# Inner stage of a Mamba layer for one block alone, the other blocks' projections as pieces of the scan stage

## The diff under test

`l1_inner` now works for block 0 alone: statistics and norm of its 4 tiles first, four projections, one convolution on TensorE and three on VectorE, the rows and the step size of this block. It also turns the other blocks' normalised rows into `hT`, makes the diagonals of all 16 taps, stores `xs` and `ssm` of block 0, and issues the first fetches of states and rows. The z projections of block 0 leave it as well. In `l1_blocks` a table `HEAD` says which pieces a slot makes: `z` gate projection, `x` projection, `c` convolution (all on TensorE, with diagonals), `r` rows, `s` the step's column, `d` the spread step. The softplus of a block is made on GpSimd with its `Exp` and `Ln` on ScalarE and a reciprocal on VectorE. The additions of `out_b` and `m_beta` on GpSimd move into slots 0 to 15. Expert weights are fetched in slots 14 to 21 and 24 to 31. The variance of the norms uses `bn_aggr` in place of five small operations, the logits are copied out by ScalarE, and their normalisation is three slots later and has two operations fewer. Buffers are laid out anew so that the early pieces share room with expert weights fetched later.

```diff
 def l1_inner(nc, c):
         @block.gpsimd
         def _(e):
+            e.memset(c.xm[:, :, :, :], 0.0).then_inc(cleared, 1)
+            clear_spent(e, spent)
...
         @block.tensor
+            turn(0)
+            for q in range(DC):
+                for j in range(CJ):
+                    m = e.matmul(in_ps[q][:, :], c.w_x[:, j, q * P:(q + 1) * P], c.hT[:, j, 0:BT],
+                                 start=(j == 0), stop=(j == CJ - 1))
+                m.then_inc(x_t, 1)
...
+            for i in range(1, BLOCKS):
+                turn(i)
...
         @block.vector
-            for h in range(BLOCKS - 1):
-                convolve(h + 1)
+            first, others = list(range(KT_)), list(range(KT_, TILES))
+            statistics(first)
+            normalised(first, 1)
+            statistics(others)
+            taps_of(ON_V)
+            for q in range(ON_V):
+                convolve(q)
+            normalised(others, 2)
...
+            for i in range(1, BLOCKS):
                 for j in range(CJ):
+                    e.wait_ge(turned, i * CJ + j + 1)
+                    e.tensor_copy(c.hT[:, j, i * BT:(i + 1) * BT], turn_banks[(i - 1) * CJ + j][:, :]).then_inc(moved, 1)
...
+HEAD = [["z00", "z01"], ["z02", "z03"], ["x10", "x11", "x12"], ["x13", "c10"], ["c11", "z10"], ["c12", "z11"], ["c13", "z12"],
+        ["r10", "z13", "s10"], ["x20", "x21", "x22"], ["x23", "c20"], ["c21", "z20"], ["c22", "d10", "z21"], ["c23", "z22"],
+        ["r20", "z23", "s20"], ["x30", "x31", "x32"], ["x33", "c30"], ["c31", "z30"], ["c32", "d20", "z31"], ["c33"],
+        ["r30", "z32", "s30"], ["z33"], [], [], ["d30"]]
...
 def l1_blocks(nc, c):
+            def head(n):
+                kind, i, q = tasks[n]
+                to = task_bank(n)
+                if before(n) >= 0:
+                    e.wait_ge(*head_kept.at("done", before(n)))
+                if kind in "zx":
+                    w = c.w_z if kind == "z" else c.w_x
+                    for j in range(CJ):
+                        m = e.matmul(to, w[:, j, q * P:(q + 1) * P], c.hT[:, j, i * BT:(i + 1) * BT],
+                                     start=(j == 0), stop=(j == CJ - 1))
+                if kind == "c":
+                    e.wait_ge(*head_kept.at("done", task_at["x", i, q]))
+                    for k in range(TAPS):
+                        m = e.matmul(to, c.diag[:, q * TAPS + k, :], c.xm[:, q, :, k:k + T],
+                                     start=(k == 0), stop=(k == TAPS - 1))
...
-                for n in gates_of(s):
-                    gate(n)
+                for n in head_of(s):
+                    head(n)
                 if 1 <= s <= N:
                     sums(s - 1)
...
         @block.scalar
-                for n in gates_of(s):
-                    silu(n)
+                for n in head_of(s):
+                    keep_head(n)
+                if soft_of(s, 1):
+                    soft_exp(soft_of(s, 1))
+                if soft_of(s, 2):
+                    soft_log(soft_of(s, 2))
...
         @block.gpsimd
+                if s < BLOCKS:
+                    residual(s)
+                if s in (4, 6, 11, 15):
+                    shift((4, 6, 11, 15).index(s))
...
         @block.sync
-                if 8 <= s < 8 + 2 * E:
-                    fetch_weight(s - 8)
+                if 14 <= s < 14 + E:
+                    fetch_weight(s - 14)
+                if 24 <= s < 24 + E:
+                    fetch_weight(s - 24 + E)
```

More of the change, by code:

```diff
@@ L2257, in l1_inner @@
 def l1_inner(nc, c):
+    spent = SPENT[:]
+    SPENT.clear()
     with ExitStack() as ctx:
         sb, ps, sem = tensors(nc, ctx, "mi")
[L2263 to L2269, removed]
@@ L2279, in l1_inner @@
[L2279 to L2285, removed]
@@ L2286, in l1_inner @@
[L2286 to L2290, removed]
+        lx = Moments(sb, "lx", TILES)
@@ new lines, in l1_inner @@
+        xn_ps = [ps(f"xn_ps{j}") for j in range(CJ)]
+        in_ps = [ps(f"in_ps{q}") for q in range(DC)]
+        conv_ps, row_ps = ps("conv_ps"), ps("row_ps")
+        acc = [sb(f"acc{u}", [P, BT]) for u in range(ON_V)]
+        lg, na, ez, wz, lz, dz, mz, step = (sb(f"dt_{k}", [P, KT_]) for k in
+                                            ("lg", "na", "ez", "wz", "lz", "dz", "mz", "step"))
+        loaded, cleared, made, ready = sem("loaded"), sem("cleared"), sem("made"), sem("ready")
+        x_out, ssm_out = sem("x_out"), sem("ssm_out")
@@ L2291, in l1_inner @@
         block = ctx.enter_context(nc.Block())
+        taps = c.vec["conv_w"]
+        bias = c.vec["in_b"]
+        turn_banks = xn_ps + in_ps
         @block.sync
         def _(e):
[L2295 to L2300, removed]
@@ L2311, in _ @@
[L2311 to L2316, removed]
+            e.dma_start(c.w_x, c.d["l1_w_in"][:, :, 0:DI]).then_inc(loaded, 16)
+            e.dma_start(c.w_rows, c.d["l1_w_x"]).then_inc(loaded, 16)
+            e.dma_start(c.w_z, c.d["l1_w_in"][:, :, DI:2 * DI]).then_inc(loaded, 16)
+            e.wait_ge(silus, DC)
@@ new lines, in _ @@
+            for j in range(4):
+                e.dma_start(c.d["xs"][0, :, :, j, :].rearrange("q r t -> r q t"), c.xc[T * j:T * j + T, :, :]).then_inc(x_out, 16)
+            e.wait_ge(x_out, 4 * 16)
+            fetch_states(e, c, 0)
+            e.wait_ge(rows_kept, 1)
+            e.dma_start(c.d["ssm"][:, 0:BT], c.ssm[0:2 * NS, :]).then_inc(ssm_out, 16)
+            e.wait_ge(ssm_out, 16)
+            replicate_rows(e, c, 0)
+            for u in range(1, RING):
+                fetch_states(e, c, u)
@@ L2318, in _ @@
+            e.wait_ge(loaded, 3 * 16)
         @block.gpsimd
         def _(e):
[L2320 to L2328, removed]
+            e.memset(c.xm[:, :, :, :], 0.0).then_inc(cleared, 1)
@@ L2381, in _, with turn @@
[L2381 to L2384, removed]
-            for h in range(BLOCKS - 1):
-                project(h + 1)
-                rows(h)
-                turn_step(h)
-                convolve(h + 1)
[L2390 to L2398, removed]
+            def turn(i):
+                e.wait_ge(normed, (i + 1) * KT_)
+                for j in range(CJ):
+                    if i == 1:
+                        e.wait_ge(kept_rows, CJ)
+                    elif i:
+                        e.wait_ge(xs, DC)
+                    to = turn_banks[(max(i - 1, 0)) * CJ + j]
+                    for k in range(KT_):
+                        t = e.transpose(to[:, k * P:(k + 1) * P], c.xn[:, i * KT_ + k, j * P:(j + 1) * P], c.ident[:, :])
+                    t.then_inc(turned, 1)
@@ new lines, in _ @@
+            m.then_inc(conv_t, 1)
+            for q in range(DC):
+                at = (ON_V, 0, 1, 2)[q]
+                e.wait_ge(silus, q + 1)
+                m = e.matmul(row_ps[0:NR, :], c.w_rows[:, at, :], c.xc[:, at, :], start=(q == 0), stop=(q == DC - 1))
+            m.then_inc(rows_t, 1)
+            e.wait_ge(rows_kept, 1)
+            for k in range(KT_):
+                m = e.matmul(conv_ps[:, k:k + 1], c.ssm[2 * NS:NR, k * P:(k + 1) * P], c.ones[2 * NS:NR, 0:1],
+                             start=True, stop=True)
@@ L2400, in _ @@
+            m.then_inc(lg_t, 1)
+            for i in range(1, BLOCKS):
+                turn(i)
+            e.wait_ge(stepped, 1)
+            for k in range(KT_):
+                m = e.matmul(row_ps[:, k * P:(k + 1) * P], step[:, k:k + 1].broadcast_to([P, P]), c.ident[:, :],
+                             start=True, stop=True)
+            m.then_inc(spread, 1)
         @block.vector
         def _(e):
-            N.start(e)
-            CV.start(e)
-            D.start(e)
-            e.memset(xm[:, :, :, :], 0.0).then_inc(made, 1)
@@ new lines, in normalised, with taps_of @@
+            def normalised(tiles, n):
+                e.wait_ge(std, n)
+                at = slice(tiles[0], tiles[-1] + 1)
+                e.reciprocal(lx.rstd[:, at], lx.std[:, at]).then_inc(*own())
+                e.wait_ge(*own.now())
+                for k in tiles:
+                    e.tensor_scalar(c.xn[:, k, :], c.X[:, k, :], lx.both[:, k, 0:1], lx.rstd[:, k:k + 1],
+                                    ALU.subtract, ALU.mult).then_inc(normed, 1)
+            def taps_of(q):
+                for k in range(TAPS):
+                    at = q * TAPS + k
+                    e.tensor_scalar(c.diag[:, at, :], c.ident, taps[:, at:at + 1], None, ALU.mult).then_inc(diag_made, 1)
@@ new lines, in convolve @@
+            def convolve(q):
+                e.wait_ge(xs, q + 1)
+                a = by_batch(acc[q][:, :])
+                for k in range(TAPS):
+                    x = c.xm[:, q, :, k:k + T]
+                    w = taps[:, q * TAPS + k:q * TAPS + k + 1]
+                    if k == 0:
+                        e.tensor_scalar(a, x, w, None, ALU.mult).then_inc(*own())
+                    else:
+                        e.wait_ge(*own.now())
```

(45 more changed lines are left out.)

519 lines of the change are left out of this document (284 added, 235 removed).

## What the kernel has to compute

```python
xz = x @ in_proj_w.T + in_proj_b                 # x: normalised rows, 256 -> 2 * 512
x_main, z = jnp.split(xz, 2, axis=-1)
xc = conv_general_dilated(x_main, conv_w, ...)   # causal, 4 taps, per channel, within 32 steps
xc = silu(xc + conv_b)
ssm = xc @ x_proj_w.T + x_proj_b                 # 512 -> 16 + 16 + 1
B_param, C_param, delta = ssm[..., :16], ssm[..., 16:32], softplus(ssm[..., -1:])
# scan over time: h = exp(A * dt) * h + dt * B_t * x_t ; y = sum(h * C_t) + D * x_t
y = (y * silu(z)) @ out_proj_w.T + out_proj_b
# residual, layernorm, and a mixture of 8 experts (256 -> 512 -> 256) over every row
```

## Baseline

| | |
|---|---|
| median of 3 runs | 1777.63 us |
| profiled execution | 1769.4 us, span 1767.4 us |
| TensorE (PE) busy | 1357.9 us (77%) |
| VectorE (DVE) busy | 1268.6 us (72%) |
| ScalarE (ACT) busy | 1043.7 us (59%) |
| GpSimd (POOL) busy | 764.0 us (43%) |
| mean granted TensorE clock | 0.868 of full |

### Profiler output for the unedited kernel

One profiled execution on the slowest core, in us unless ns is written; L12 is line 12 of the kernel. 1 busy time (PEld: TensorE's weight loads), 2 busy tenths in 40 slices (PEclk: granted clock), 3 DMA queues, 4 the chain that ended last, 5 costly groups with the idle time before them and its releaser, 6 DMA issues. The chain is left out here.

```text
span 1767.4 us, 33624 instructions
## 1 busy us (share of the span) xinstructions
PE 1357.9 (77%) x12612; PEld 770.4 (44%) x12612; DVE 1268.6 (72%) x2316; ACT 1043.7 (59%) x1868; POOL 764.0 (43%) x808
## 2 busy tenths in 40 slices
PE   6999348978679887887846947344788799699898
PEld 4544124656544355555523322011345445355566
DVE  3598899951368776777658549999999899984200
ACT  1576346533444377788644346533897798885554
POOL 2255000000232434434404016666788688876443
PEclk9999668989779989789968968556999899999999
DMA  6397200000145567777412368997665565460000
GB/s 253 138 359 288 90 0 0 1 0 0 67 150 170 170 129 130 129 146 128 74 35 90 95 162 203 252 222 186 162 148 120 120 155 136 115 146 10 1 13 13
DMA packets 152517, 212.37 MB, mean 120 GB/s; under 512 B 107200, under 2 KB 112256, under 8 KB 139297
## 3 DMA queue, kind: packets, MB, share of 16 engines
q1 hardware_dynamic: 152356, 210.23, 46.3%
HBM read 155.37 MB, written 31.75 MB: 106 GB/s over the span
## 5 line engine op out<-in xcount | busy, mean ns | idle before, releaser
L2819 POOL TENSOR_TENSOR mf_st<-mf_st,mf_c_rep 128x1024 f32<-128x1024 f32 x128 | 301.2, 2353 | 200.7 <-DVE mf_st L2887 200.5
L2887 DVE TENSOR_TENSOR_SCAN mf_st<-mf_dA,mf_u_ps 128x512 f32<-128x512 f32 x256 | 310.2, 1212 | 0.0
L2710 PE MATMUL mf_y_ps<-mf_st,c_consts 128*32 128x512 f32 x512 | 129.8, 719 | 131.0 <-POOL mf_st L2819 95.6
L2998 ACT ACTIVATE mf_dA<-c_dt,c_neg_a 128x496 f32<-128x496 f32 x256 | 163.8, 699 | 67.7 <-DVE mf_st L2887 67.2
L2881 DVE TENSOR_TENSOR mf_u_ps<-mf_st,mf_b_ps 128x512 f32<-128x512 f32 x256 | 177.7, 694 | 20.8 <-DMA mf_st<-xs 9.5
L2842 POOL TENSOR_TENSOR mf_hid<-mf_g,mf_hid 128x512 f16<-128x512 f32 x128 | 149.0, 1165 | 97.1 <-ACT mf_g L3015 96.9
L3012 ACT ACTIVATE mf_hid<-mf_eh,c_vecs 128x512 f16<-128x512 f32 x128 | 88.0, 687 | 123.6 <-PE mf_eh L2761 123.2
L2761 PE MATMUL mf_eh<-mf_parts,mf_w 128*128 128x512 f16 x480 | 122.8, 394 | 22.4 <-POOL mf_parts L2838 20.5
L259 POOL TENSOR_TENSOR c_parts<-mg_ln_hT,c_parts 128x512 f16<-128x512 f32 x8 | 9.1, 1156 | 296.8 <-ACT c_parts L250 296.8
L2123 DVE TENSOR_REDUCE t_mx<-t_s_ps 128x2 f32<-128x514 f32 x128 | 88.0, 688 | 51.9 <-PE t_s_ps L2009 51.7
L2781 PE MATMUL mf_ey<-mf_w,mf_hid 128*128 128x256 f16 x960 | 120.3, 276 | 0.0
(11 more groups left out here) (519 smaller groups left out, 3004.5 us busy)
## 6 DMA issues: line engine op xcount, KB each, us to landing
mf_st<-xs SPq DMA_DIRECT2D x64, 1024.0 KB, 7.2
a_ctx_t<-in_ctx_t SPq DMA_DIRECT2D x16, 1024.0 KB, 9.1
a_ctx_n<-in_ctx_n SPq DMA_DIRECT2D x16, 1024.0 KB, 8.0
cqs<-a_whole_rows SPq DMA_DIRECT2D x16, 512.0 KB, 7.0
mo_raw<-in_l_w SPq DMA_DIRECT2D x16, 512.0 KB, 4.1
ws<-mo_split SPq DMA_DIRECT2D x32, 256.0 KB, 2.6
c_cq<-cqs SPq DMA_DIRECT2D x16, 512.0 KB, 5.1
mf_w<-ws SPq DMA_DIRECT2D x20, 256.0 KB, 10.8
```

The lines of the kernel that those rows point to most:

```text
L2710: m = e.matmul(y_ps[T * j:T * j + T, :], c.pick[:, gg, :], st[u % RING][:, j, :], start=(gg == 0), stop=(gg == 3))
L2819: e.tensor_tensor(half(u, h), half(u, h), over(c_rep[u // UNITS % 2][:, :], [P, 2, BT], 1), ALU.mult).then_inc(hcs("done"), 1)
L2887: e.tensor_tensor_scan(st[u % RING][:, j, :], dA[:, n % AHEAD, :], u_ps[j % 2][:, :], 0.0, ALU.mult, ALU.add).then_inc(hs("done"), 1)
L2998: e.activation(by_batch(dA[:, n % AHEAD, :])[:, :, 1:], dt, ACT.Exp, scale=c.neg_a[:, at:at + 1]).then_inc(dAs("done"), 1)
```

## A guess before measuring

VectorE was taken to pace the first 24 slots, with TensorE needing about as much after the change, behind a front without scans. 1777.6 - 70 (front) + 10 (8 late sums, 2 GpSimd and ScalarE) = 1718 us, range 1697 to 1742.

## Timing with the edit

Change in run time: -3.2%.

The changed kernel takes 1721.9 us (median of 4 runs, 1720.78 to 1727.55) against 1779.62 us for the kernel before: a ratio of 0.968 (95% interval 0.965 to 0.972), 57.7 us less.

The account below looks back on a forecast made before the run.

Parts of the forecast that it names:

- large term: Ahead of the first scan: one block's chain in place of four, 70 us removed from the path to the end.
- small term: First 24 slots of the last stage: 10 us added, 8 for late sums delaying fetches, 2 for GpSimd and ScalarE.
- The front: Inner stage to first scan: features stored at about 27 us, first scan after about 47 us, 70 us removed.
- The early fetch of the states: Before the first scan: states' fetch or step size's small operations, and turning other blocks, 16 to 18 us after the store.
- The first slots: Slots 0 to 19 take 116 products against 24 before; 8 us charged for late sums, 2 us for GpSimd and ScalarE.
- the charge for TensorE: First slots: TensorE needs 7 to 8 us in a slot, about as much as VectorE; late sums delay fetches, 8 us.
- The clock: First 24 slots: TensorE should get its full clock once busy, where it had run at half clock.
- The strongest way to a slower kernel: TensorE stays at half clock, first 24 slots stretch by some 85 us, 1790 us; slower by over 0.5%: 0.03.
- The later slots: Last stage after the first slots: stay as they were, no change in time.
- GpSimd and ScalarE: First slots: GpSimd's residual additions and ScalarE's copies and table loads fit with little room, 2 us more.
- The 2 us: First slots: the charge for GpSimd's residual additions and ScalarE's copies and table loads.

## Looking back

### Why the prediction was right, and where not

The forecast of 1718 us was 3.9 us under the measured 1721.9 us. Its large term was right for the reasons given. Its small term was right in size by luck: the cost that it named was not there, one that it did not name was, and a gain that it put at nothing made up for a good part of that.

**The front (right).** The main cause of the gain is that only one block's chain is left ahead of the scans. The forecast put the first scan 47 us after the stage's start where it had been 117 us; it came at 47.9 us, and 69.1 us went: 15.4 us ahead of the store of the features, which was put at 27 us and came at 26.7 us in place of 42.1 us, and 53.7 us behind it, where most of the other three blocks' work had stood. That GpSimd's additions hold up the convolutions was shown by leaving four of them out of the kernel before: three taps fell from 8.24 to 2.32 us, the store came 5.5 us sooner and the kernel ran at 0.996 of its time. The early fetch of the states, which the forecast counted in, is worth 5.5 us: undone, the kernel took 1727.4 us.

**The first slots (size by luck, wrong cause).** The forecast charged 10 us for the pieces moved into the scan stage, 8 of them because TensorE would need as long in a slot as VectorE and late sums would delay the fetches. The last stage did get 11.5 us longer, 14.4 us of it in the first 24 slots. But the charge for TensorE is the step that failed. With four z buffers and the fetch of z one slot earlier, TensorE was busy 161.8 us in 24 slots, 6.7 us in one, where 7 to 8 us had been forecast; there, leaving out 64 of the 116 products of these slots changed the last stage from 711.9 to 711.5 us, and VectorE was busy 187.8 of 192.4 us either way. The cost was the way of z through DRAM: the six slots among the first 24 in which a store of z held ScalarE up or z was used took 19.3 us more than before, and none more with four buffers and the earlier fetch. The change makes the first block's z in slots 0 and 1, with two buffers, and fetches it back in slot 3 behind the states for use in slot 5. A store took 8.3 us to land, the next 7.5 us, the load 13.2 us from its issue, and VectorE waited 18.8 us for z in six places, 8.2 us of it for this round trip and the rest because the later fetches stood a slot too late in the queue. Late sums did delay a fetch, as forecast, but not because TensorE had too much to do: it waited 7.4 us for ScalarE, and ScalarE 10.5 us for a z buffer whose store had not landed. With the fetch one slot earlier alone, VectorE's waits for z were 2.0 us and the kernel took 1697.8 us. The profile before told enough to see it: it had no such wait, with z of that block stored long ahead and the fetch made in slot 0; the diff moved both, and the forecast priced neither.

**The clock (right).** The strongest way to a slower kernel was that TensorE would stay at half its clock. With work in every slot its granted clock was 0.83 to 0.94 where 60 us of the kernel before had shown 0.50 (0.90 against 0.63 over the first 184 us), and all 116 products (24 of them stood there before) fitted beside the scans.

**The later slots (wrong).** The forecast said that they stay as they were, a term put at nothing without a reason. But the change also shortened the variances: with `bn_aggr` in place of small operations, one of which took 2.39 us beside GpSimd, the six slots of the variances fell from 71.3 to 59.5 us, 10 us of it behind slot 24. In the kernel before, the small operations alone gave the same 10.8 us (0.994). The later place of the logits, the other part of them, is worth nothing: put back, the kernel took 1715.8 us. So slot 24 to the last scan took only 3.7 us less than before (364.4 in place of 368.1 us). In slots 24 to 31 the late fetch of z cost 5.2 us (69.6 us, and 64.4 us with the fetch one slot earlier), which is what the logits' later place would have gained there (70.0 us before), and the slots with the next two blocks' logits took 5.0 us more.

So the near hit of the total had luck in it: the charge for TensorE was not due, the charge for z, about 24 us, was not made, and the gain of the variances, about 12 us, was not seen. Another 2.9 us went in slot 14, in which the kernel before waited for states; that this comes from the later fetch of the expert weights was not tested.

**GpSimd and ScalarE (not refuted).** They were said to fit with little room, for 2 us. With z's waits gone and all their work in place, the first 24 slots took 192.6 us, less than the 197.2 us before, and a plain slot 7.5 us as before. Moving GpSimd's four additions of out_b and their stores out of the first slots left the time as it was (1724.2 us). The 2 us were not measured by themselves.

### What to carry to other kernels

When work moves out of a serial front into a pipelined stage, add up the engines, but then follow every value that now makes a round trip through DRAM: from the store's landing, through the number of buffers, to the place of the fetch in its queue and the slot that uses it. A round trip that had 100 us of slack before may have three slots after. One slot more in the order of the queue gave 24 us here, where leaving out more than half of the products gave 6 us at most, within the noise.

When a change has several small parts, count the slots that each touches, one by one, in both traces. A total that comes out right can hide a loss of 24 us behind a gain of 12 us, and a part that gains in one slot can lose as much in another. When two waits stand beside each other in a slot, removing one may be worth nothing; price such parts together.

### What the runs showed of the hardware

A small VectorE operation can cost as much as a large GpSimd one beside it. This is one operation on the 128 x 4 x 8 logits, in the changed kernel and, below, in the one with the fetch a slot earlier, where GpSimd was idle at that moment:

```profile
1254.93 2.36 POOL L2865 TENSOR_TENSOR c_st<-c_st,c_c_rep 128x1024 f32<-128x1024 f32 x1
...
1255.06 2.28 DVE L3021 TENSOR_TENSOR mf_lg<-mf_lg,c_rows 128x32 f32<-128x32 f32 x1
...
1226.84 0.19 DVE L3021 TENSOR_TENSOR mf_lg<-mf_lg,c_rows 128x32 f32<-128x32 f32 x1
```

The same operation takes 0.19 us when GpSimd is still and 2.28 us when it begins just behind one of GpSimd's, and it ends where that one ends. The scans and the products of the last stage kept their 1.21 and 0.69 us beside the same GpSimd operation; each has one operand in PSUM. The Trainium skill, page "SBUF — State Buffer", section "Who interferes with whom", states that a VectorE instruction with two SBUF inputs takes the second through a read interface shared with GpSimd and contends with a GpSimd instruction that reads SBUF, that the shared pair of ports is an exclusive lock, and that one with at most one SBUF input outside the two-port modes doesn't contend. The trace agrees on all three.

The store of 256 KB of z landed after 8.3 us, while the DMA engines were 0.79 busy. The Trainium skill, page "DMA: Bandwidth & Descriptors", section "Anatomy of one DMA — SWDGE (gpsimd) path", gives a fit of 2.0 us and the bytes at 436 GB/s, for another way of issuing; by it an estimate is 2.6 us. The measurement decides here, though the fit is met elsewhere in the same trace: 32 stores of 256 KB of split weights landed after 2.6 us (median), with the DMA engines 0.67 busy. What stood ahead of z's store was a fetch of 1 MB, issued 0.6 us before it and landed 0.7 us before it; the next store of z landed 0.5 us behind such a fetch. So a round trip has to be priced by what its queue was given just ahead of it, and by the landings of the trace.
